# A graph layer's edge rows: 36 chunks moved from SyncE's row loads to Pool's gathers

**Profile.** How to read it: one execution, slowest core, us unless ns; L and a number is a source line. 1 busy time by engine, 2 the same in 40 slices (tenths; PEclk the granted TensorE clock), 3 DMA queues, 4 the chain that set the end, 5 groups by cost and what they waited for, 6 DMA issues and landing times.

```text
span 2986.9 us, 45674 instructions
## 1 busy us (share of the span) xinstructions
PE 1698.9 (57%) x10568; PEld 1289.1 (43%) x10568; DVE 1299.6 (44%) x4148; ACT 344.9 (12%) x427; POOL 1519.3 (51%) x1610
## 2 busy tenths in 40 slices
PE   0005646656655765665655665664664665665667
PEld 0003534544544544543444453553553543444445
DVE  3354533534443543543443443543443543443443
ACT  2250100100100100100100100100100100010000
POOL 7516545544554554554554554554554554554553
PEclk9997777877777777777777776777777777777778
DMA  7463322332332332332322232332332332332332
GB/s 254 153 211 95 101 84 84 98 90 80 90 95 74 97 101 72 93 101 73 99 86 84 82 96 74 97 100 72 98 93 77 101 91 75 90 101 72 97 97 67
DMA packets 141489, 290.71 MB, mean 97 GB/s; under 512 B 38542, under 2 KB 86026, under 8 KB 138142
## 3 DMA queue, kind: packets, MB, share of 16 engines
q0 software_dynamic: 76896, 210.08, 24.7%
q10 hardware_dynamic: 49922, 54.25, 5.5%
q1 hardware_dynamic: 14396, 23.45, 2.5%
HBM read 262.02 MB, written 25.60 MB: 96 GB/s over the span
## 4 chain that ended last, share of the span: by engine, by line
SPq 57%; issue 35%; DMA 2%; DVE 2%; another core or an unknown queue 1%; PE 1%; ACT 1%; DVEq 0%; ACTq 0%
SPq L361 48%; SPq L356 8%; DMA rows<-h_table 1%; DMA room<-x 1%; DVE stats L639 1%; PE psum L1051 1%; ACT psum L501 1%; PE psum L983 0%; DMA h_table<-room 0%; PE psum L976 0%; DVE mv L646 0%; DVE rstd L673 0%; DVE root L671 0%; DVE unfit_p L710 0%
## 5 line engine op out<-in xcount | busy, mean ns | idle before, releaser
L435 POOL DMA_INDIRECT rows<-h_table,src_i x1506 | 1426.2, 947 | 1416.4 <-PE psum L1051 778.5
L850 DVE TENSOR_TENSOR room<-room,psum 128x256 f32 x1661 | 693.9, 418 | 1488.9 <-PE psum L1051 822.9
L1051 PE MATMUL psum<-onehot,rows 128*128 128x128 f16 x6260 | 715.6, 243 | 923.3 <-DMA rows<-h_table 437.5
L983 PE MATMUL psum<-w_sb,room 128*128 128x256 f32 x3104 | 1146.8, 493 | 139.4 <-DVE result L801 69.7
L1051 PEld LDWEIGHTS psum<-onehot,rows 128*128 128x128 f16 x6260 | 519.1, 109 | 1232.3 <-issue 469.6
L983 PEld LDWEIGHTS psum<-w_sb,room 128*128 128x128 f32 x3104 | 672.5, 245 | 230.2 <-issue 102.9
L776 DVE TENSOR_SCALAR onehot<-lane,base_i 128x128 f16<-128x128 f16 x1565 | 432.5, 277 | 67.8 <-DVE room L850 2.8
L524 ACT COPY room<-zeros 128x2048 f32<-128x2048 f32 x94 | 178.4, 1898 | 2253.4 <-DVE result L804 1328.3
L988 PE MATMUL psum<-w_sb,own_hT 128*128 128x256 f32 x384 | 121.4, 399 | 4.1 <-issue 3.9
L1092 PE MATMUL psum<-unfit_p,ones 128*1 128x6 f32 x2 | 0.2, 171 | 195.1 <-DVE room L681 195.1
L424 POOL DMA_INDIRECT raw<-x,src_i x96 | 92.1, 959 | 31.1 <-issue 28.9
(11 more groups left out here) (68 smaller groups left out, 252.8 us busy)
## 6 DMA issues: line engine op xcount, KB each, us to landing
rows<-h_table SPq DMA_DIRECT2D x4608, 1.0 KB
rows<-h_table ACTq DMA_DIRECT2D x2944, 1.0 KB
rows<-h_table,src_i POOLq DMA_INDIRECT x1506
own<-h_table ACTq DMA_DIRECT2D x97, 128.0 KB
own_x<-x ACTq DMA_DIRECT2D x97, 128.0 KB
out<-result ACTq DMA_DIRECT2D x97, 128.0 KB
room<-x SPq DMA_DIRECT2D x12, 1024.0 KB
h_table<-room ACTq DMA_DIRECT2D x12, 1024.0 KB
```

The lines of the kernel that those rows point to most:

```text
L435: nc.gpsimd.indirect_dma_start(out=rows[:, q % NB, :], out_offset=None, in_=table[:, :], in_offset=bass.IndirectOffsetOnAxis(ap=src_i[:, c ...
L850: nc.vector.tensor_tensor(window, window, sum_of(c).rearrange("p (a w) -> p a w", w=W), ALU.add).then_inc(added, 1)
L983: nc.tensor.matmul(ps_out[:, 0:D], nodes[:, m, :], w_sb[:, h, r, :], start=(m == 0), stop=False)
L1051: last = nc.tensor.matmul(sum_of(c)[:, h * P:(h + 1) * P], now[:, part * D + h * P:part * D + (h + 1) * P], onehot[:, k, :], start=(part = ...
```

**Timings so far.**

| | before |
|---|---|
| time, median of 3 runs | 2994.99 us (2993.07 to 2998.95) |
| profiled execution | 2988.57 us, its span 2986.9 us |
| TensorE matmul busy | 1698.9 us (57%) |
| VectorE busy | 1299.6 us (44%) |
| ScalarE busy | 344.9 us (12%) |
| Pool busy | 1519.3 us (51%) |
| mean granted clock of TensorE | 0.773 of full |
| chain that ended last | SPq 57%, issue 35%, DMA 2%, VectorE 2% |

**Computes.**

```python
h = jnp.maximum(_layernorm(x, axis=-1), 0.0)
hx = jnp.einsum('ni,rio->rno', h, weight)
msg = hx[edge_type, src]
agg = jax.ops.segment_sum(msg, dst, num_segments=num_nodes)
node_repr = agg * 0.5 ** 0.5 + h_bias
out = x + node_repr + (h @ loop_weight) * 0.5 ** 0.5
```

**Modification.** SyncE fetches no rows. Its 36 chunks join those that Pool gathers, and the three buffers that SyncE had are added to Pool's 15. ScalarE's 23 chunks stay as they are.

```diff
-    NB = 15
-    SB = 3
+    NB = 18
     AB = 2
...
-    SYNC_K = K // 2
-    SYNC_STEPS = [range(3, STEPS - 1, 8), range(6, STEPS - 1, 8), range(8, STEPS - 1, 8)]
...
-    list_ranges = [(K * steps[0] + SYNC_K, K * steps.step, len(steps)) for steps in SYNC_STEPS]
     scalar_chunks = [K * s + SCALAR_K for s in SCALAR_STEPS]
-    list_ranges.append((K * SCALAR_STEPS[0] + SCALAR_K, K * SCALAR_STEPS.step, len(SCALAR_STEPS)))
+    list_ranges = [(K * SCALAR_STEPS[0] + SCALAR_K, K * SCALAR_STEPS.step, len(SCALAR_STEPS))]
...
-        rows = sb("rows", [P, NB + SB + AB, 2 * D], fp16)
+        rows = sb("rows", [P, NB + AB, 2 * D], fp16)
...
-                sp.wait_ge(list_ready, 1)
-                for j in range(len(sync_chunks)):
-                    fetch_rows(j)
...
-                        if c in sync_chunks:
-                            j = sync_chunks.index(c)
-                            pe.wait_ge(sync_landed[j % SB], 16 * P * (j // SB + 1))
-                            now = rows[:, NB + j % SB, :]
-                        elif c in scalar_chunks:
+                        if c in scalar_chunks:
```

More of the change, by code:

```diff
@@ L55, in relational_graph_layer @@
     SCALAR_ROWS = [(0, 32), (32, 64), (64, 96), (96, 128)]
-    SYNC_LOAD = 32
     ROW_BYTES = 4 * D
@@ L80, in relational_graph_layer @@
     table_bytes = table.rearrange("n d -> (n d)").bitcast(mybir.dt.uint8).rearrange("(a b) -> a b", a=1)
-    sync_steps = sorted(s for steps in SYNC_STEPS for s in steps)
-    sync_chunks = [K * s + SYNC_K for s in sync_steps]
-    list_ranges = [(K * steps[0] + SYNC_K, K * steps.step, len(steps)) for steps in SYNC_STEPS]
     scalar_chunks = [K * s + SCALAR_K for s in SCALAR_STEPS]
-    list_ranges.append((K * SCALAR_STEPS[0] + SCALAR_K, K * SCALAR_STEPS.step, len(SCALAR_STEPS)))
+    list_ranges = [(K * SCALAR_STEPS[0] + SCALAR_K, K * SCALAR_STEPS.step, len(SCALAR_STEPS))]
     listed = [a + d * i for a, d, n in list_ranges for i in range(n)]
@@ L225, in relational_graph_layer @@
         landed = [sem(f"rows_landed{b}") for b in range(NB)]
-        sync_landed = [sem(f"sync_rows_landed{b}") for b in range(SB)]
         scalar_landed = [sem(f"scalar_rows_landed{b}") for b in range(AB)]
@@ L348, in _ @@
             sp.dma_start(bias_b[:, :], h_bias.broadcast_to([P, D])).then_inc(s_w, 16)
[L350 to L362, removed]
             def general_tile(t, n):
@@ L555, in fetch_rows @@
                 for p in range(a, b):
-                    act.dma_start(rows[p:p + 1, NB + SB + j % AB, :].bitcast(mybir.dt.uint8),
+                    act.dma_start(rows[p:p + 1, NB + j % AB, :].bitcast(mybir.dt.uint8),
                                   table_bytes[:, bass.ds(start[p - a], ROW_BYTES)]).then_inc(scalar_landed[j % AB], 16)
@@ L1035, in tensor_step @@
                     else:
-                        if c in sync_chunks:
-                            j = sync_chunks.index(c)
-                            pe.wait_ge(sync_landed[j % SB], 16 * P * (j // SB + 1))
-                            now = rows[:, NB + j % SB, :]
-                        elif c in scalar_chunks:
+                        if c in scalar_chunks:
                             j = scalar_chunks.index(c)
                             pe.wait_ge(scalar_landed[j % AB], 16 * P * (j // AB + 1))
-                            now = rows[:, NB + SB + j % AB, :]
+                            now = rows[:, NB + j % AB, :]
                         else:
```

**Effect.** Faster: a run takes 14.9% less time than it did.

The kernel after takes 2548.07 us (median of 8 runs, 2544.39 to 2555.81), the kernel before beside it 2996.97 us. The ratio is 0.851, with a 95% interval of 0.8494 to 0.8527: 449 us, or 15%, faster.

A forecast was written before the change was run, and what follows sets the result against it. The prediction took SyncE's row fetch to bound the kernel; after its removal, Pool's 1542 gathers give 2154 us, plus about 130 us of unnamed waits (2284) and some 16 us of uncovered waits: 2300 us, range 2180 to 2450.

The forecast's parts named there:

- SyncE's fetch bounds the kernel: SyncE's row loads, 211.5 to 2949.4 us, 0.594 us a row, were said to bound the kernel before; 0.95 chance of faster.
- 1542 gathers at 1.25 us set a floor of 2154 us: Pool's gathers: start at 206 us, 1928 us at undisturbed pace, 20 us after the last, 2154 us in all.
- TensorE should keep up: TensorE's busy time, some 17 us a step, was put against Pool's floor of about 20 us a step.
- the sum: Forecast of the kernel's time: 2154 us for Pool's gathers, about 130 for unnamed waits, some 16 for uncovered waits: 2300.
- Pool's unnamed waits, 159.7 us: Pool's 98 waits of unnamed release, said not to look like TensorE's doing and to stay, adding about 130 us.
- Jams between the engines: TensorE and ScalarE run close to Pool's floor per step, so jams could cost another 100 us, setting the upper bound.
- 18 buffers leave only some 16 us of waits uncovered: Pool's waits on TensorE or ScalarE that the 18 gather buffers don't cover, taken as some 16 us.
- The way to a slower kernel: If the gather queue or consumers set the 1.83 us mean pace, gathers would end at about 3052 us; slower: chance 0.03.

**Why the prediction was wrong in size and right in direction.**

The main cause of the gain: TensorE no longer waits for rows that SyncE loads one by one. Before, it stood 437.5 us for them, 36 times; after, never, and the kernel is 449 us faster (2548.07 us against 2996.97). The time stayed 248 us above the 2300 us forecast, because beside Pool's gathers the signals by which TensorE releases VectorE and Pool come late: with all but 18 gathers left out the same instructions of TensorE and VectorE took 1710.53 us. That it is the waiting, and neither the buffers nor the load on the chip alone, the runs show: with 15 buffers instead of 18 the kernel takes 2549.39 us, as with 18; with SyncE still loading 24 chunks' rows that nobody awaits it takes 2600.23 us, 51 us more but 388 us under the kernel before (2987.79 beside it).

Point by point:

- *SyncE's fetch bounds the kernel, and its removal makes it faster.* Right. Its queue held 57% of the chain of waits, and none after.
- *1542 gathers at 1.25 us set a floor of 2154 us.* The arithmetic of an undisturbed Pool is right (0.946 us and a gap of 0.30, still seen after), but this floor does not set the time. The gathers came 1.505 us apart, and 1541 x 1.505 = 2319 us instead of 1928.
- *TensorE should keep up, since its busy time is some 17 us of a step.* This is the step that failed. Busy time counts what an engine does when it is let go, not how late it is let go. While Pool gathers, VectorE got TensorE's signals late: the add of a step's 17th chunk began 4.84 us (median of 96 steps) after its matmul's modelled end, in one of them 5.7 us though VectorE stood idle for 3.73 of them, and TensorE stood in turn. With all but 18 gathers left out and the same instructions on TensorE and VectorE, the add began 0.14 us behind (median), VectorE's unnamed waits fell from 508.3 to 8.4 us, and the kernel took 1710.53 us. So the engines can keep up, but not beside the gathers. The spans differ by 2551.2 - 1708.8 = 842 us, or 0.55 us for each of the 1524 gathers left out; no row of the sum had this term.
- *Pool's unnamed waits, 159.7 us, are not TensorE's doing and should stay.* They stayed in size (181.1 us, some 154 beyond the usual gap), and taking them in was right, but they are TensorE's doing: the only signal that Pool's loop of gathers waits for is that of a summed chunk, which TensorE gives. VectorE had three times as much under the same name (499.2 us before), and the sum left those out.
- *Jams between the engines could cost another 100 us.* Named, but too small as a bound: the sum had 146 us of waits over the floor of 2154 and so came to 2300, and the measured time lies 2548 - 2300 = 248 us over that.
- *18 buffers leave only some 16 us of waits uncovered.* This is the term of the sum in which the failed step shows. Pool waited 278.0 us for TensorE with 18 buffers (some 231 us beyond the usual gap of 0.30 for each of 156 waits), and 275.1 with 15. With the measured waits in place of the forecast ones the sum comes to 2154 + 154 + 231 = 2539 us, against 2548 measured. Buffers cover a short delay; they can't cover a consumer that is slower in the mean.
- *The way to a slower kernel: the pace of 1.83 us belongs to the queue or the consumers and not to SyncE.* Wrong in outcome, yet nearly half of it was real: without SyncE the pace went to 1.505 us and not to 1.25.

The granted clock is part of the difference: it was 0.817 in the kernel after, where TensorE's waits for VectorE's adds went up to 6.4 us, and 0.967 with the gathers left out, where they went up to 2.4 us. TensorE was busy for 1616.8 us in the one and 1330.3 in the other, with the same matmuls, so about 287 of the 842 us are matmuls that took longer, and the other 555 are idle time of TensorE. That the waiting is what lowers the clock was not tested by itself.

What stays open is what in a gather holds the others back. It is not the bytes: at 512 bytes a row instead of 1 KB the ratio to the kernel before was 0.8497, against 0.851. Nor is it mainly the depth between TensorE and VectorE: four PSUM sums instead of six cost 0.6%. Pool's instruction, its descriptors and the signals of its landings remain, and the profile shows none of them as a releaser. The trace itself lacks signals beside gathers (933 of VectorE's 1661 adds left one, 1657 with the gathers left out), so its own records may share the path that is held; no run here tells these apart.

**What to carry to other kernels.**

Before a sum is built on the undisturbed pace of the next engine in line, look at what the others do in the same trace while that engine runs and while it stands: here a stream of row loads went from 37 rows in 14 us to 15, and that was a sign that gathers hold others back. Large totals under an unnamed releaser belong in the forecast even off the critical path. A row-by-row stream on a second queue to relieve Pool was dearer than the gathers it saved: moving SyncE's chunks gave 15%, moving ScalarE's as well another 1.1%. The Trainium skill, "DMA: Bandwidth & Descriptors", section "Issuing engines are not separate DMA queues", says that DMAs started on several engines share the same DMA engines and save only issue time; the 51 us of the unawaited stream fit that the streams were not free of each other.

**What was not expected of the hardware.**

Gathers of Pool slow what has no data in common with them. TensorE's signals of summed chunks came in bunches, 627 of 1518 less than 0.15 us behind the one before, and 4 of 1662 with the gathers left out; VectorE's signals to TensorE were on time (0.058 us in the median) in both. ScalarE's register moves, 29 ns in the median, took up to 780 ns beside gathers and at most 37 ns without; SyncE's took up to 712 ns beside them and 29 ns while Pool stood. Halving the bytes of the gathers, from 214.80 to 113.74 MB, changed the ratio by no more than its interval.
